# Moving the small matmuls to the ends of jobs, reading four column sums singly, and cutting the last output tile into four

**Trace summary.** One profiled execution on the slowest core, in us unless ns is written; L12 is line 12 of the kernel. 1 busy time (PEld: TensorE's weight loads), 2 busy tenths in 40 slices (PEclk: granted clock), 3 DMA queues, 4 the chain that ended last, 5 costly groups with the idle time before them and its releaser, 6 DMA issues.

```text
span 2777.9 us, 38012 instructions; the slowest of 8 cores (2767.0 to 2777.9 us)
## 1 busy us (share of the span) xinstructions
PE 2647.1 (95%) x12298; PEld 1135.5 (41%) x12298; DVE 1445.7 (52%) x2068; ACT 1441.2 (52%) x1510; POOL 126.5 (5%) x243
## 2 busy tenths in 40 slices
PE   6788888899999999999999999999999999999998
PEld 2333333344333333333333334544444444444443
DVE  3666666665588888888888886720000000000013
ACT  3555555545899999999999993420000000000012
POOL 1000000000000000000000000000000000000000
PEclk9899999999999999999999999999999999999999
DMA  8233333444000011111101004354334343465435
GB/s 134 35 60 62 61 61 61 76 77 89 26 5 8 13 20 20 27 20 25 26 12 25 5 1 137 121 104 76 67 70 75 63 76 65 81 126 99 75 63 197
DMA packets 46269, 169.87 MB, mean 61 GB/s; under 512 B 5416, under 2 KB 9512, under 8 KB 41840
## 3 DMA queue, kind: packets, MB, share of 16 engines
q0 software_dynamic: 34272, 125.47, 26.9%
q1 hardware_dynamic: 11808, 41.99, 4.2%
HBM read 271.92 MB, written 20.97 MB: 105 GB/s over the span
## 4 chain that ended last, share of the span: by engine, by line
PE 79%; ACT 8%; issue 4%; DVE 4%; DMA 4%; DVEq 0%; ACTq 0%; POOL 0%; POOLq 0%; SPq 0%
PE S L1149 15%; PE yps L1164 13%; PE ops L1315 11%; PE gup L1279 11%; PE gup L1265 10%; ACT P L949 4%; PE accp L1119 4%; PE accp L1094 3%; PE wop L1200 3%; PE accp L1069 3%; DMA xt<-xT 3%; ACT xsq L837 1%; DVE kc L534 1%; PE ssp L1035 1%; ACT ksq L872 1%
## 5 line engine op out<-in xcount | busy, mean ns | idle before, releaser
L949 ACT ACTIVATE P<-S 128x1536 bf16<-128x1536 f32 (+1 forms) x704 | 929.7, 1437 | 19.6 <-PE S L1149 9.9
L661 DVE TENSOR_TENSOR accs<-accs,P 128x1536 f16<-128x1536 f16 (+1 forms) x640 | 591.1, 924 | 124.5 <-ACT P L949 116.4
L1149 PE MATMUL S<-qth,KT_sb 128*128 128x512 bf16 x2048 | 556.1, 378 | 14.9 <-ACT P L949 5.5
L1164 PE MATMUL yps<-P,V_sb 128*128 128x512 bf16 x2048 | 557.1, 379 | 0.2
L794 DVE TENSOR_TENSOR hid<-sg,gup 128x512 bf16<-128x512 bf16 x86 | 59.0, 688 | 571.1 <-PE gup L1283 571.1
L996 ACT ACTIVATE sg<-gup 128x512 bf16<-128x512 f32 x86 | 51.3, 597 | 581.1 <-PE gup L1272 581.1
L1265 PE MATMUL gup<-xn2T,wg 128*128 128x512 bf16 x1376 | 311.0, 379 | 1.3 <-DVE hid L794 1.3
L1279 PE MATMUL gup<-xn2T,wu 128*128 128x512 bf16 x1376 | 310.8, 379 | 0.0
L1315 PE MATMUL ops<-wdc,hid 128*128 128x512 bf16 x1376 | 302.4, 379 | 0.0
L1164 PEld LDWEIGHTS yps<-P,V_sb 128*128 128x128 bf16 x2048 | 198.9, 97 | 241.7 <-issue 2.5
L1149 PEld LDWEIGHTS S<-qth,KT_sb 128*128 128x128 bf16 x2048 | 160.3, 96 | 335.7 <-issue 235.4
(11 more groups left out here) (175 smaller groups left out, 1928.4 us busy)
## 6 DMA issues: line engine op xcount, KB each, us to landing
xt<-xT POOLq DMA_DIRECT2D x62, 512.0 KB, 6.2
wg<-wg_r POOLq DMA_DIRECT2D x43, 512.0 KB, 6.1
wu<-wu_r POOLq DMA_DIRECT2D x43, 512.0 KB, 8.1
wdc<-wd_r POOLq DMA_DIRECT2D x40, 512.0 KB, 5.2
wq<-wq_h POOLq DMA_DIRECT2D x16, 512.0 KB, 6.4
wo<-woT POOLq DMA_DIRECT2D x16, 512.0 KB, 5.3
xr<-x_my SPq DMA_DIRECT2D x8, 1024.0 KB, 6.8
x2d<-x SPq DMA_DIRECT2D x8, 1024.0 KB, 4.7
```

The source lines that it names most:

```text
L661: v.tensor_tensor(a[:, 0:w], a[:, 0:w], P_sb[n % NP][:, 0:w], ALU.add).then_inc(add_done, 1)
L949: a.activation(P_sb[n % NP][:, 0:w], S_ps[n % 2][:, 0:w], AF.Exp, scale=SCALE, bias=SHIFT).then_inc(e_done, 1)
L1149: mm = te.matmul(S_ps[n % 2][:, j * 512:(j + 1) * 512], KT_sb[:, kvh * NT + kt * 128:kvh * NT + (kt + 1) * 128], qth[h % 2][:, qb * 512:(q ...
L1164: mm = te.matmul(yps[u % 2][:, :], V_sb[:, kvh * NT + kt * 128:kvh * NT + (kt + 1) * 128], P_sb[n % NP][:, j * 512:(j + 1) * 512], start=( ...
```

**Timings so far.**

| | us |
|---|---|
| median of 3 executions | 2779.81 |
| profiled execution, its own time | 2779.71 |
| its span on the slowest core | 2777.9 |
| TensorE busy in the span | 2647.1 (95%) |
| TensorE busy from 200 to 300 us, in the key and value blocks | 87.61 of 100 |
| TensorE busy from 2080 to 2770 us, in the feed-forward | 686.80 of 690 |
| wait of the output projection's first matmul (L1200) for `yT` (L698) | 2.1, once |
| last store: end of the last VectorE instruction (2773.62) to the end of the span | 4.3 |

**Task.**

```python
def reference(x, Wq, Wk, Wv, Wo, ...):          # x: 1 x 8192 x 2048
    h = layernorm(x)
    q = rms_norm(heads16(h @ Wq.T)); k = rms_norm(heads4(h @ Wk.T)); v = heads4(h @ Wv.T)
    y = softmax(q @ k.T * 128 ** -0.5) @ v       # 4 query heads per key head
    vn = v / norm(v);  y = y - sum(y * vn) * vn
    x = x + layernorm(y @ Wo.T)
    h = layernorm(x)                             # then 2 of 8 low-rank experts by a router
    gate = h @ W_gate + lora(h) + experts(h);  up = h @ W_up + lora(h) + experts(h)
    hid = silu(gate) * up
    return x + layernorm(hid @ W_down + lora(hid) + experts(hid))
```

**Modification.** The matmul of `sum_sq` and those of `x_sums` leave the middle of a job's 16 matmuls (after the 11th and the 14th) and stand behind its last one; in the value part the last key tile's `sum_sq` stands after 20 matmuls in place of 12. In the first block `sum_sq` follows two jobs later, and `negS` is written one column at a time, each as soon as its column sum is there. The output projection asks for the next-to-last `yT` only at its last head. The last output tile is scaled, added and stored in four parts, ScalarE writing scaled values into another buffer.

```diff
--- before.py
+++ after.py
@@ -381,14 +381,18 @@
             s.wait_ge(x2_st[i], 16 * (NMY // 2))
         for t in range(3):
             s.dma_start(out=x2r[t][:, :], in_=x2d[tokens(t), :]).then_inc(x2r_in[t], 16)
-        for t in range(NMY):
+        for t in range(NMY - 1):
             s.wait_ge(out_done, t + 1)
             s.dma_start(out=out[tokens(t), :], in_=x2r[t % 3][:, :]).then_inc(out_st[t % 3], 16)
             if t + 3 < NMY:
                 s.wait_ge(out_st[t % 3], 16 * (t // 3 + 1))
                 s.dma_start(out=x2r[t % 3][:, :], in_=x2d[tokens(t + 3), :]).then_inc(x2r_in[t % 3], 16)
+        for c in range(4):
+            s.wait_ge(out_done, NMY + c)
+            part = slice(c * 512, (c + 1) * 512)
+            s.dma_start(out=out[tokens(NMY - 1), part], in_=x2r[1][:, part]).then_inc(out_st[1], 16)
         s.wait_ge(out_st[0], 48)
-        s.wait_ge(out_st[1], 48)
+        s.wait_ge(out_st[1], 96)
         s.wait_ge(out_st[2], 32)
 
     def gpsimd(g):
@@ -524,11 +528,8 @@
 
         def centre(i):
             b, c = divmod(i, 4)
-            if i == 0:
-                v.wait_ge(sk_done, NKV)
-                v.tensor_scalar(negS[:, :], accp[4][:, 0:NKV], -1.0, None, ALU.mult).then_inc(ns_done, 1)
-                v.wait_ge(ns_done, 1)
             v.wait_ge(kq_done, i + 1)
+            v.wait_ge(ns_done, c + 1)
             if i >= 2:
                 v.wait_ge(kh_done, i - 1)
             v.scalar_tensor_tensor(kc[i % 2][:, :], mbe[b % 2][:, 0:512], negS[:, c:c + 1], accp[(8 * b + c) % 5][:, :],
@@ -576,12 +577,21 @@
             x_add(0, hh)
             q_add(0, hh)
         fold(0)
+
+        def col_sum(j):
+            v.wait_ge(sk_done, j + 1)
+            v.tensor_scalar(negS[:, j:j + 1], accp[4][:, j:j + 1], -1.0, None, ALU.mult).then_inc(ns_done, 1)
+
+        col_sum(0)
+        col_sum(1)
         spread(0)
         neg_mean(0)
         for b in range(NBLK):
             more = 1 <= b < NBLK - 1
             for j in range(4):
                 i = 4 * b + j
+                if b == 0 and j == 1:
+                    col_sum(2)
                 centre(i)
                 if more and j == 0:
                     x_add(b + 1, 1)
@@ -594,6 +604,8 @@
                     own_centre(0, j - 1)
                 if j >= 1:
                     hat(i - 1)
+                if b == 0 and j == 1:
+                    col_sum(3)
                 if more and j == 2:
                     q_add(b + 1, 1)
                 if more and j == 3:
@@ -810,8 +822,14 @@
             v.bn_aggr(mvE[:, :], bnE[:, t * 24:(t + 1) * 24]).then_inc(eva_done, 1)
             v.wait_ge(er_done, t + 1)
             v.scalar_tensor_tensor(nmE[:, :], mvE[:, 0:1], -1.0, rE[:, :], ALU.mult, ALU.mult).then_inc(en_done, 1)
+            x = x2r[t % 3]
+            if t == NMY - 1:
+                for c in range(4):
+                    part = slice(c * 512, (c + 1) * 512)
+                    v.wait_ge(xm_done, t + 1 + c)
+                    v.tensor_tensor(x[:, part], x[:, part], x2r[2][:, part], ALU.add).then_inc(out_done, 1)
+                break
             v.wait_ge(xm_done, t + 1)
-            x = x2r[t % 3]
             v.scalar_tensor_tensor(x[:, 0:1536], ffn[:, t * 1536:(t + 1) * 1536], rE[:, :], x[:, 0:1536], ALU.mult, ALU.add)
             v.scalar_tensor_tensor(x[:, 1536:2048], ops[t][:, :], rE[:, :], x[:, 1536:2048],
                                    ALU.mult, ALU.add).then_inc(out_done, 1)
@@ -1006,6 +1024,13 @@
             rsqrt(rE[:, :], lnE[:, :], mvE[:, 1:2], LN_EPS).then_inc(er_done, 1)
             a.wait_ge(en_done, t + 1)
             a.wait_ge(x2r_in[t % 3], 16 * (t // 3 + 1))
+            if t == NMY - 1:
+                a.wait_ge(out_st[2], 32)
+                for c in range(4):
+                    src = ffn[:, t * 1536 + c * 512:t * 1536 + (c + 1) * 512] if c < 3 else ops[t][:, :]
+                    a.activation(x2r[2][:, c * 512:(c + 1) * 512], src, AF.Identity, scale=rE[:, :],
+                                 bias=nmE[:, :]).then_inc(xm_done, 1)
+                break
             a.activation(x2r[t % 3][:, :], x2r[t % 3][:, :], AF.Identity, bias=nmE[:, :]).then_inc(xm_done, 1)
 
     def tensor(te):
@@ -1068,21 +1093,17 @@
                         xt_wait(4 * b + cb // 4)
                     mm = te.matmul(accp[n % 5][:, :], wk_sb[j][:, cb * 128:(cb + 1) * 128], xt_at(b, cb),
                                    start=(cb == 0), stop=(cb == NCB - 1))
-                    if cb == 10 and j >= 1 and b >= 2 or cb == 10 and j >= 2 and b == 1:
-                        sum_sq(i - 1)
-                    if cb == 13 and (b == 1 and j == 1 or b >= 2 and j == 0):
-                        x_sums(b)
                 mm.then_inc(kq_done, 1)
                 if b == 0:
+                    if j >= 1:
+                        te.wait_ge(ns_done, j)
                     col_sum(j)
-                    if j == 1:
-                        x_sums(0)
-                if b == 1 and j == 1:
-                    sum_sq(i - 1)
+                if j == (0 if b >= 2 else 1):
+                    x_sums(b)
+                if j == 1 and b >= 1 or j >= 2:
+                    sum_sq(i - 1 if b >= 1 else i - 2)
             if b == 0:
-                te.wait_ge(ns_done, 1)
-                sum_sq(0)
-                sum_sq(1)
+                te.wait_ge(ns_done, NKV)
                 te.wait_ge(mb_done, 1)
             for cb in range(NCB):
                 if b == 0 and cb % 4 == 0:
@@ -1104,7 +1125,7 @@
                         sv.then_inc(svp_done, 1)
                 if b == 0 and cb == 1:
                     sum_sq(2)
-                if cb == (5 if b == 0 else 2):
+                if cb == (5 if b == 0 else 4):
                     sum_sq(4 * b + 3)
         for q, (h, part) in enumerate(QJ):
             i, n = NKJ + q, 8 * NBLK + q
@@ -1118,8 +1139,6 @@
             for cb in range(NCB):
                 mm = te.matmul(accp[n % 5][:, :], wq_sb[h % 6][:, cb * 128:(cb + 1) * 128], xt_at(14 + part, cb),
                                start=(cb == 0), stop=(cb == NCB - 1))
-                if cb == 10 and q >= 1:
-                    sum_sq(i - 1)
                 if cb == 13 and q % 2 == 1 and 2 <= q // 2 <= NMY + 1:
                     t = q // 2 - 2
                     te.wait_ge(vn_done, t + 1)
@@ -1131,6 +1150,8 @@
                         tr = te.transpose(miscb[:, j * 128:(j + 1) * 128], vnst[:, j * 128:(j + 1) * 128], eye_sb[:, :])
                     tr.then_inc(vtr_done, 1)
             mm.then_inc(kq_done, 1)
+            if q >= 1:
+                sum_sq(i - 1)
 
         def scores(n):
             u, g = divmod(n, NG)
@@ -1196,6 +1217,8 @@
             for h in range(h0, h1):
                 if t == 0 and half == 0:
                     te.wait_ge(wo_in[h], 16)
+                    if h == NH - 1:
+                        te.wait_ge(yT_done, NU - 1)
                 for c in range(2):
                     mm = te.matmul(wop[(2 * t + half) % 3][:, c * 512:(c + 1) * 512],
                                    yT[h // 4][:, (h % 4) * TPC + t * 128:(h % 4) * TPC + (t + 1) * 128],
@@ -1229,7 +1252,7 @@
                 mm = te.transpose(T1b[0:72, k * 128:(k + 1) * 128], tok[:, k * 72:(k + 1) * 72], eye_sb[:, :])
             mm.then_inc(wt_done, 1)
 
-        te.wait_ge(yT_done, NU - 1)
+        te.wait_ge(yT_done, NU - 2)
         te.wait_ge(c_in, 32)
         for s in range(NMY):
             if s == NMY // 2:
```

**Effect.** Faster: a run takes 0.89% less time than it did.

The changed kernel takes 2755.6 us (median; 2754.95 to 2756.03) against 2779.81 us: ratio 0.9911, 95% interval 0.9892 to 0.993, so about 25 us less.

What follows compares the result with a forecast made beforehand. The prediction took TensorE's waits in the key and value blocks, behind a 4.33 us chain, as the limit the change acts on. Gains of 23 + 4 + 2 + 3 less 1 made 31 us: 2749 us, 80% range 2736 to 2765 us.

Steps and rivals of the forecast that it cites:

- The blocks: Key and value blocks: 4.33 us between sums of squares stays, eight more matmuls hidden per block, 1.7 us each block, 23 us.
- The rival: Key jobs: asking later stretches the chain itself, each of 45 jobs loses up to 0.8 us, time 2790 us; no chance given.
- the eight matmuls: Key and value blocks: eight more matmuls per block done in waits that exist anyway, 8 x 0.2155 = 1.7 us a block.
- one price of asking later: Start of attention: first exponentials follow the last query's root about 1 us later, a loss of 1 us.
- First block: First key and value block: key chain starts during its jobs instead of after them, about 4 us gained.
- Output projection: Output projection: it loses its wait, 2 us gained.
- The last tile: End of kernel: 2.0 us scaling, 2.5 us adding and 4.3 us store become a four-part pipeline, about 3 us less.

**Why the prediction was right in its main term and missed another.**

The forecast was 31 us less, 2749 us; measured were about 25 us less, 2755.6 us. The main cause lies in the key and value blocks, where 25.4 us were won: the sums of squares (the small matmul that TensorE does for each key tile) stand at the ends of the key jobs, and a block's last one stands behind 20 value matmuls in place of 12. With the 20 alone put back to 12, the changed kernel took 2778.3 us, ratio to the kernel before 0.9994; the 20 alone, in the kernel before, won 6 us in the blocks. That the whole came within 6 us or so is partly luck: a loss of 9.4 us in the query jobs, of which 1 us was forecast, was in part made up by gains of 2.4 us in the blocks and 1.6 us in the first block beyond the forecast.

- **The blocks: right, and the main cause.** It was said that the 4.33 us from one key tile's sum of squares to the next would stay, being a chain over TensorE, VectorE and ScalarE, and that eight more matmuls per block would be done in waits that exist anyway, 23 us over the blocks. Measured: 4.34 us between sums of squares after the change; 14 blocks from 484.55 to 459.2 us, 25.4 us. With ScalarE's square of the next block's x taken out of the chain, two sums of squares behind key jobs came 3.67 us apart, and the time fell to 2736.9 us: that the chain binds is shown. The rival, a chain stretched by asking later (2790 us), did not come; its figure does not follow from its own terms either, since 45 jobs at 0.8 us are 36 us, and 2749 + 36 is 2785 us.
- **How the eight matmuls are hidden** was stated too simply. Each interval between two sums of squares lasts as long as the longer of the chain, 4.33 us, and TensorE's own matmuls in it, the small one included, at 0.216 us each. Before, the last interval held 5 key and 12 value matmuls, 17 in all, and the chain set it: 4.33 us. The five now stand ahead of that interval and make room for the eight that come in from behind: 20 matmuls and the small one, 4.53 us, just over the chain. That is 0.2 us more against eight matmuls, 1.7 us, fewer behind: 1.5 us a block, 21 us over 14 blocks; what made the other 4 us is not shown. The value part's number alone made it 25 matmuls, 5.61 us, and gained 6 us in the blocks; the key part alone left 12, with the interval at 4.33 us, and the blocks took 482 to 487 us, next to no gain.
- **Part of the 25.4 us may be the clock.** On core 3 the granted clock, a mean over its two levels of 1.2 and 2.4 GHz, was 0.95, 1.00, 0.97 and 1.00 in the four stretches of 100 us from 100 to 500 us before, and 1.00 in each after. Most of the difference is not clock, for the changed kernel with 12 value matmuls needed 482 us on two cores at 1.00 as well, 22 to 23 us more than with 20. Why the clock was higher after the change is open: it is not the shorter idle time alone, since TensorE of one of these two cores (core 7) stood idle for 53.0 of those 400 us, at 1.00, and that of core 3 before for 48.7 us, at 0.98.
- **The query jobs: the term that was missed.** The prediction named one price of asking later for a sum of squares, about 1 us at the first exponentials of attention. The stage of the query jobs grew by 9.4 us (121.6 to 130.95). Eight times TensorE's four transposes of normalised values stood for 1.0 us in the middle of a job, 7.9 us in all. They wait for a VectorE product, which stands in VectorE's list behind the `hat` of a query tile (its scaling by the root of its mean square); and that `hat` ends later since its sum of squares is asked for at the end of the job. With the query jobs' sums of squares put back alone, the stage took 121.6 us and the kernel 2747.1 us; with only the transposes moved to the job's end, the stage took 124.1 us. The step left out was to follow VectorE's list on from the late instruction to what stands behind it. The wait at the first exponentials is there as well, 1.2 us before and 2.3 us after.
- **First block:** its key chain was to start during its jobs instead of after them, 4 us; 5.6 us were measured between the first two sums of x, not isolated by a run.
- **Output projection:** 2 us were forecast from its one wait of 2.1 us for the last head. The wait is no longer in the trace, but the stages around it vary by 2 to 4 us between cores, so its worth in time stays open.
- **The last tile:** scaling, adding and storing in four parts were to save 3 us; 1.7 us were measured. Scaling and adding won 0.9 us, the store 0.8 us: from the last VectorE instruction to the end of the span it is 3.5 us with a quarter of the bytes left to store, 4.3 us with all. No run isolated this part.

The Trainium skill ("TensorE: Matmul & The Clock Gate", "Wait — 56ns, not 53.3ns?") gives 215.7 ns between starts of 512-column matmuls at the full clock. The trace agrees: 20 value matmuls in 4.32 us (285.89 to 290.21), 0.216 us each.

**What to carry to other kernels.**

Where an in-order engine waits at a link of a chain that runs over other engines, moving the wait does not shorten the chain; it pays as far as each interval between two links is filled with about as much independent work as the chain lasts, no less (idle) and no more (late). Here 12, 20 and 25 matmuls and a small one in an interval with a chain of 4.33 us made it 4.33, 4.53 and 5.61 us. Count that interval by interval, and look for the foreign instruction in the chain first: putting one 1.05 us ScalarE instruction elsewhere gained another 19 us here (2755.6 to 2736.9 us). When an instruction is asked for later, follow the lists of all engines behind its consumers: what is delayed may be a neighbour that has nothing to do with it, as the transposes were here (8 waits of 1.0 us).

**What was not expected of the hardware.**

A store's time follows its bytes only in part: from issue to landing a part of 256 KB took 2.6 us (median of four, issued 0.7 us apart) and a tile of 1,024 KB 3.9 us. Of that, 0.8 us reached the end here: from the end of the last VectorE instruction to the end of the span it took 3.5 us after the change and 4.3 us before.
